# A two-layer transformer megakernel: second attention without masked query copies, queries ahead of keys, other fillers and shares

## The chip, the cores and the metric

One Trainium2 chip, eight cores on two dies. The program runs on all eight; a pair of cores takes one of the four sequences, each core 256 of its 512 tokens as its own outputs, and no core waits for another. The metric is the device time in microseconds of the slowest core.

## What is computed

Four layers, each with a residual sum and a layer norm behind it, on x of shape (4, 512, 128), float32:

```python
x = _layernorm(x + _L0_attn_ref(...))   # differential attention, 8 heads, 2 softmaxes each, RMS norm per head
x = _layernorm(x + _L0_ffn_ref(...))    # pattern layer: mean of gelu(x @ patterns), three top-k picks, one row per sequence
x = _layernorm(x + _L1_attn_ref(...))   # own layer norm, 16 heads of 8, rotary on 4 of the 8, softmax, projection, + X
x = _layernorm(x + _L1_ffn_ref(...))    # router, top 2 of 8 experts, squared relu, plus a shared expert
```

In the second attention scores = q k' / sqrt(8) over 512 keys for 16 heads; in the experts each of nine weight pairs gives `square(relu(x @ w_fc.T)) @ w_proj.T`, weighted per token.

## The kernel before

The code is written out by hand for five engines, with semaphores; each of the four layer functions returns one instruction stream for each engine, and the streams are joined in that order. TensorE (PE), VectorE (DVE), ScalarE (ACT), GpSimd (POOL) and SyncE (SP, which issues loads) each run their stream in order.

**Weights in chunks.** The experts' weights come as 18 chunks of 128 x 512 (two more hold the patterns). For each, `Cutter` (L145 to L165) has GpSimd make a high half (L155), scale the chunk (L158) and subtract (L161). `M.cuts` says which chunks are cut where: ten by the end of the first attention, chunks 10 and 11 behind the first pick, 12 and 13 behind the aggregate (`agg_c`), 14 behind the second norm, 15 once the queries and keys are split, 16 to 19 in the second attention. Four stages (`M.wst`) are loaded by SyncE as they come free (`load_chunks`, L137).

**Pattern layer.** A top-k is a ranking: for each block m of 128 values VectorE compares the earlier blocks (`beats_earlier`, L182 and L185) and the own block (`beats_own`, L190) with every value, ScalarE adds up (L199), and TensorE counts with matmuls against ones (`count`, L201 to L212, matmuls at L208). There are three rankings of 8, 4 and 8 blocks (`M.ranks`). Ahead of each count but the last TensorE executes filler matmuls on a constant tile (`warm`, L436 and L837), 2, 3 and 2 of them (`M.fill`). A pick on VectorE (L942, L943) waits for the count; then a kept product (L818) and a matmul that spreads its sum (L824).

**Second norm to second attention.** Normalized tokens are transposed (L870) into one bank, four fillers stand behind, ScalarE copies all 512 columns with scale and bias (L912), and TensorE projects keys (L875), queries (L877), values (L879), then 20 fillers and 6 more (L1136). VectorE multiplies by cosine and sine (`products`, L996), adds (`rotate`, L1001), ScalarE makes the float16 high halves (L915), VectorE the low ones (`low`, L1005). Keys come first everywhere. The halves are copied by DMA into the stacks `M.Q1` and `M.K1`, by SyncE (L810) and ScalarE (L918). In a stack each of four heads has a band of 32 partitions; the band's last row is free for the maxima.

**Second attention** (`layer1_attention`). Four groups g of four heads j. For each group, scores are computed twice: once with queries as rows (`score_max`, L1143, over 31 rows of the head's band) so that VectorE can take maxima (L1269), which are transposed (`turn_max`, L1152) and added to the queries' free row (L1275); and once transposed (`score_t`, L1163), for ScalarE's exponentials (L1241). For `score_t` GpSimd copies the group's queries four times, each copy multiplied by a 0/1 column that leaves one head (L1111), and the matmul contracts all 128 partitions:

```python
mm = pe.matmul(PS[:, 4 + n % 3, i * SQ:(i + 1) * SQ], M.K1[:, g, (first + i) * P:(first + i + 1) * P],
               M.Q1m[:, J * (g % 2) + j, :], start=True, stop=True)
```

`Plan1` sets the order of maxima and turns; score n waits for exponential n - 3. `product(k)` (L1182) multiplies exponentials by values into 32 output partitions for each head. After the last product the outputs are copied, transposed (L1225), divided (L1291, L1292), transposed again (L1230) and projected (L1233).

**Experts** (`layer1_experts`). 18 units u, two to a weight pair. `hidden(u)` is 6 matmuls (L1356 to L1360), `project(u)` 12 (L1375 to L1377), with hidden five units ahead. ScalarE does a relu (L1404), a float32 square (L1414) and a float16 square (L1415); for the units in `multiplied`, six of 18, VectorE does the float32 square (L1492). VectorE subtracts for the low half (L1501) and adds up (L1510). The logits (L1389) stand behind `hidden(0)`.

## Time and profile before

| what | us |
|---|---|
| median of three runs | 243.25 (242.49 to 246.11) |
| the profiled execution | 244.43 |
| span of its slowest core, first to last instruction | 242.8 |
| spans of the eight cores | 237.5 to 242.8 |
| busy: TensorE, VectorE, ScalarE, GpSimd | 201.4, 151.9, 147.1, 109.9 |

The profile is of the slowest core. A line of the timeline is: start, length, engine, source line, operation, output <- input, shape, how many were merged, and in brackets idle time of the engine ahead of it and what ended it. "PEclk" is the share of its full clock that TensorE was granted. Lengths of merged lines reach from the first one's start to the last one's end; a matmul's end includes its latency.

### The profile page before, as it was taken

Reading aid. Unit: us, or ns where it says so; the run is one execution under the profiler, and the core shown is the slowest. Engines: PE = TensorE matmul, PEld = TensorE weight load, DVE = VectorE, ACT = ScalarE, POOL = GpSimd, SP = SyncE. Lnnn points to the kernel's source line nnn. Section 1 sums busy time; section 2 is a strip of 40 time slices with the busy share of each in tenths; the row PEclk is TensorE's granted clock in tenths of the full one; section 3 lists DMA queues with packets and bytes.
Section 4 is the critical chain, followed back from the end, with each engine's and each line's share of the span. In section 5 each row is a group of like instructions: output and inputs, shape, how many; then the busy total and the mean of one; then the engine's idle time right before and its main releaser. Section 6 shows DMA issues by size and latency. Waiting matters only on the chain.

```text
span 242.8 us, 4765 instructions; the slowest of 8 cores (237.5 to 242.8 us)
## 1 busy us (share of the span) xinstructions
PE 201.4 (83%) x1354; PEld 105.8 (44%) x1354; DVE 151.9 (63%) x309; ACT 147.1 (61%) x342; POOL 109.9 (45%) x145
## 2 busy tenths in 40 slices
PE   6859679889789769889988975998889888899961
PEld 2222244333344335584542522453233334578951
DVE  0434759889987977175361566554987503389883
ACT  2337749998997993204763564410077773799990
POOL 1035556899999972833417070123176790000000
PEclk9967758999999999999999999899999999999999
DMA  5796731001010169861001111004100000000000
GB/s 132 191 241 149 227 120 45 3 5 39 1 46 0 45 142 308 225 192 43 1 1 47 43 43 46 0 0 145 41 1 1 3 3 0 0 3 1 4 0 22
DMA packets 18264, 15.54 MB, mean 64 GB/s; under 512 B 2880, under 2 KB 15168, under 8 KB 18240
## 3 DMA queue, kind: packets, MB, share of 16 engines
q1 hardware_dynamic: 17520, 14.66, 22.4%
q10 hardware_dynamic: 720, 0.59, 0.8%
q8 instruction: 11, 0.18, 0.3%
q14 instruction: 13, 0.11, 0.2%
HBM read 11.38 MB, written 0.13 MB: 47 GB/s over the span
## 4 chain that ended last, share of the span: by engine, by line
PE 42%; DVE 15%; issue 14%; POOL 14%; ACT 9%; DMA 3%; ACTq 1%; DVEq 1%; POOLq 0%; SPq 0%
POOL exp_ring L332 5%; POOL exp_ring L330 5%; PE PS L436 5%; PE PS L1182 3%; PE PS L392 3%; PE PS L1163 3%; DVE turned L1269 3%; PE PS L405 3%; PE PS L417 2%; DMA k_stack<-qk_parts 2%; ACT exp_ring L1415 2%; PE PS L837 2%; ACT exp_ring L1404 2%; DVE turned L190 1%; PE PS L396 1%
## 5 line engine op out<-in xcount | busy, mean ns | idle before, releaser
L661 DVE TENSOR_REDUCE neg_max<-PS 128x2 f32<-128x1024 f32 x32 | 38.0, 1213 | 7.9 <-PE PS L405 7.9
L332 POOL TENSOR_TENSOR exp_ring<-exp_ring 128x512 f32<-128x512 f32 x21 | 27.9, 1329 | 3.4 <-POOL exp_ring L330 0.5
L1241 ACT ACTIVATE exp_ring<-PS 128x512 f32<-128x512 f32 x32 | 17.1, 608 | 17.3 <-PE PS L1163 17.1
L405 PE MATMUL PS<-k_stack,q_stack 96*128 96x512 f16 x64 | 21.7, 434 | 7.0 <-ACT exp_ring L574 4.0
L417 PE MATMUL PS<-ident,exp_ring 128*128 128x128 f32 x128 | 21.0, 288 | 6.1 <-POOL exp_ring L332 4.0
L573 ACT ACTIVATE exp_ring<-PS,neg_max 128x512 f32<-128x512 f32 x32 | 22.4, 699 | 5.2 <-DVE neg_max L661 5.1
L417 PEld LDWEIGHTS PS<-ident,exp_ring 128*128 128x128 f32 x128 | 15.0, 147 | 19.5 <-issue 18.3
L436 PE MATMUL PS<-warm 128*128 128x512 f16 x72 | 21.5, 413 | 1.9 <-DVE warm L684 1.9
L271 ACT ACTIVATE turned<-PS 128x512 f32<-128x512 f32 x27 | 16.4, 609 | 10.6 <-PE PS L417 10.5
L1269 DVE TENSOR_REDUCE turned<-PS 128x2 f32<-128x1024 f32 x16 | 18.8, 1220 | 6.2 <-PE PS L1143 6.2
L574 ACT ACTIVATE exp_ring<-PS,neg_max 128x512 f32<-128x512 f32 x32 | 22.5, 702 | 0.0
L161 POOL TENSOR_TENSOR expert_halves<-w_stage,expert_halves 128x512 f16<-128x512 f32 x18 | 21.0, 1166 | 1.9
L155 POOL TENSOR_SCALAR expert_halves<-w_stage 128x512 f16<-128x512 f32 x18 | 11.1, 616 | 23.3 <-DVE qk_parts L1005 6.2
L330 POOL TENSOR_SCALAR exp_ring<-exp_ring,cc 128x512 f32<-128x512 f32 x21 | 14.9, 710 | 10.2 <-DVE cc L673 10.2
L837 PE MATMUL PS<-warm 128*128 128x512 f16 x74 | 19.3, 392 | 0.0
L405 PEld LDWEIGHTS PS<-k_stack,q_stack 96*128 96x128 f16 x64 | 5.4, 108 | 24.9 <-issue 24.2
L1375 PE MATMUL PS<-expert_halves,exp_ring 128*128 128x128 f16 x72 | 12.9, 219 | 2.3 <-DVE exp_ring L1501 2.3
L1501 DVE SCALAR_TENSOR_TENSOR exp_ring<-turned,exp_ring 128x512 f16<-128x512 f32 x18 | 12.3, 688 | 2.4 <-ACT exp_ring L1415 2.2
L429 PE MATMUL PS<-turned,V 128*64 128x512 f32 x48 | 12.9, 616 | 1.0 <-DVE rms L709 1.0
L158 POOL TENSOR_SCALAR w_stage<-w_stage 128x512 f32<-128x512 f32 x20 | 12.5, 627 | 2.4 <-POOL expert_halves L155 2.0
L1377 PE MATMUL PS<-expert_halves,exp_ring 128*128 128x128 f16 x72 | 12.9, 219 | 0.0
L1376 PE MATMUL PS<-expert_halves,exp_ring 128*128 128x128 f16 x72 | 12.9, 219 | 0.0
(240 smaller groups left out, 443.7 us busy)
## 6 DMA issues: line engine op xcount, KB each, us to landing
w_stage<-in_fcT SPq DMA_DIRECT2D x8, 256.0 KB, 2.8
k_stack<-in_piwT SPq DMA_DIRECT2D x1, 2048.0 KB, 10.4
w_stage<-in_prT SPq DMA_DIRECT2D x8, 256.0 KB, 2.9
k_stack<-qk_parts SPq DMA_DIRECT2D x7, 128.0 KB, 4.7
q_stack<-o_squared SPq DMA_DIRECT2D x6, 128.0 KB, 2.3
k_stack<-o_squared SPq DMA_DIRECT2D x6, 128.0 KB, 2.3
q_stack<-qk_parts SPq DMA_DIRECT2D x5, 128.0 KB, 4.8
w_stage<-in_patT SPq DMA_DIRECT2D x2, 256.0 KB, 6.0
```

Of the source, the lines that this page charges most:

```text
L161: nc.gpsimd.tensor_tensor(lo, w, hi, ALU.subtract).then_inc(M.cut, 1)
L330: nc.gpsimd.tensor_scalar(c, c, M.cc[:, n % 8:n % 8 + 1], 1.0, ALU.mult, ALU.mult).then_inc(weighed, 1)
L332: nc.gpsimd.tensor_tensor(a, a, c, ALU.add).then_inc(joined[1], 1)
L405: mm = pe.matmul(PS[:, bank + half, :], stack(M.Qs, g, 2 * j + half)[:, qt * P:(qt + 1) * P], stack(M.Ks, g, 2 * j + half), start=True, st ...
L417: mm = pe.transpose(PS[:, 6, kt * P:(kt + 1) * P], M.Pr[:, 2 * n % PRING, kt * P:(kt + 1) * P], M.ident[:])
L436: pe.matmul(PS[:, 7, :], M.warm[:, 0:P], M.warm[:], start=True, stop=True)
L573: nc.scalar.activation(out[0], PS[:, bank, :], ACT.Exp, bias=neg[0], accum_out=M.s1[:, qt, 2 * g + j:2 * g + j + 1])
L574: nc.scalar.activation(out[1], PS[:, bank + 1, :], ACT.Exp, bias=neg[1], accum_out=M.s2[:, n % 8:n % 8 + 1]).then_inc(exp_done, 1)
L661: nc.vector.tensor_reduce(M.nm0[:, n % 4, :], PS[:, bank:bank + 2, :], AX.X, ALU.max, negate=True).then_inc(maxed, 1)
L837: pe.matmul(PS[:, bank, :], M.warm[:, 0:P], M.warm[:], start=True, stop=True)
L1241: nc.scalar.activation(M.Pr[:, n % RING, :], PS[:, 4 + n % 3, :], ACT.Exp, scale=A.scale).then_inc(exp_done, 1)
L1269: nc.vector.tensor_reduce(cols, PS[:, bank:bank + 2, :], AX.X, ALU.max, negate=True).then_inc(freed, 1)
```

## The change

- `count` executes the filler ahead of the last block too; in the third ranking blocks 4 to 6 get one filler more.
- `M.cuts`: chunk 12 alone behind the aggregate, 13 behind the second norm, 14 once queries and keys are split, 15 to 19 in the second attention. The condition for each place stays.
- Transposes and the copy to `M.xT` go in two halves with one filler behind each (two instead of four); queries are projected from the first half, then keys; products, rotation, halves and the copies to the stacks take queries first.
- The masked copies, their semaphore, table and buffer go; `score_t` contracts the head's 32 partitions of both stacks and waits for the added maxima.
- The outputs of three groups are transposed ahead of the last product, and divided apart from those of the last group.
- `multiplied` goes from units 0, 4, 8, 11, 14, 17 to 0, 4, 7, 9, 11, 13, 15, 17; `hidden(1)` stands ahead of the logits.

```diff
@@ count
         out = M.PS[:, self.bank, 0:self.nt]
-        if m + 1 < self.nt:
-            filler()
+        filler()
         pe.wait_ge(M.masked, self.before + m + 1)
@@ layer0_patterns, sync
-        for done, dst, i, places in ((1, M.K1, 2, (0, 2)), (2, M.Q1, 0, (0, 1))):
+        for done, dst, i, places in ((1, M.Q1, 0, (0, 1)), (2, M.K1, 2, (0, 2))):
@@ layer0_patterns, tensor
         for m in range(NTO):
-            M.ranks[2].count(pe, M, m, lambda: warm(M.fill["compare"]))
+            M.ranks[2].count(pe, M, m, lambda: warm(M.fill["compare"] + (4 <= m < NTO - 1)))
...
-        for t in range(NT):
-            pe.wait_ge(xn, t + 1)
-            mm = pe.transpose(PS[:, 5, t * P:(t + 1) * P], M.xn[:, t, :], M.ident[:])
-        mm.then_inc(xnT, 1)
-        warm(M.fill["xnT"])
+        for half in range(2):
+            for t in range(NQ * half, NQ * (half + 1)):
+                pe.wait_ge(xn, t + 1)
+                mm = pe.transpose(PS[:, 5 - half, t * P:(t + 1) * P], M.xn[:, t, :], M.ident[:])
+            mm.then_inc(xnT, 1)
+            warm(M.fill["xnT"], 7)
         pe.wait_ge(xnT_c, 1)
         for n, w in enumerate((M.Win, M.WinR)):
+            pe.matmul(PS[:, 6, n * SQ:(n + 1) * SQ], w[:, 0:D], M.xT[:, 0:SQ], start=True, stop=True).then_inc(qkv, 1)
+        pe.wait_ge(xnT_c, 2)
+        for n, w in enumerate((M.Win, M.WinR)):
             pe.matmul(PS[:, n, :], w[:, D:2 * D], M.xT[:], start=True, stop=True).then_inc(qkv, 1)
-        for n, w in enumerate((M.Win, M.WinR)):
-            pe.matmul(PS[:, 6, n * SQ:(n + 1) * SQ], w[:, 0:D], M.xT[:, 0:SQ], start=True, stop=True).then_inc(qkv, 1)
@@ layer0_patterns, scalar
-        act.wait_ge(xnT, 1)
-        nc.scalar.activation(M.xT[:], PS[:, 5, :], ACT.Identity, scale=M.gb1[:, 0:1], bias=M.gb1[:, 1:2]).then_inc(xnT_c, 1)
-        for n, (src, i, width) in enumerate(((M.rk, 2, S), (M.rq, 0, SQ))):
+        for half in range(2):
+            act.wait_ge(xnT, half + 1)
+            cols = slice(half * SQ, (half + 1) * SQ)
+            nc.scalar.activation(M.xT[:, cols], PS[:, 5 - half, cols], ACT.Identity, scale=M.gb1[:, 0:1], bias=M.gb1[:, 1:2])\
+              .then_inc(xnT_c, 1)
+        for n, (src, i, width) in enumerate(((M.rq, 0, SQ), (M.rk, 2, S))):
...
-            dst, r = ((M.K1, 1), (M.Q1, 2))[n]
+            dst, r = ((M.Q1, 2), (M.K1, 1))[n]
@@ layer0_patterns, vector
         dve.wait_ge(qkv, 2)
+        products(0, M.rq, SQ, (PS[:, 6, 0:SQ], PS[:, 6, SQ:2 * SQ]))
+        rotate(0, M.rq)
+        dve.wait_ge(qkv, 4)
         products(1, M.rk, S, (PS[:, 0, :], PS[:, 1, :]))
-        rotate(0, M.rk)
-        dve.wait_ge(qkv, 4)
-        products(0, M.rq, SQ, (PS[:, 6, 0:SQ], PS[:, 6, SQ:2 * SQ]))
-        low(0, 3, M.rk, S)
-        rotate(1, M.rq)
+        low(0, 1, M.rq, SQ)
+        rotate(1, M.rk)
...
-        low(1, 1, M.rq, SQ)
+        low(1, 3, M.rk, S)
@@ layer1_attention, gpsimd
-        cutter, per = Cutter(nc, pool, M), NCHUNK - M.cuts[4] // 3
-
-        for g in range(W):
-            pool.wait_ge(freed, A.place[("turn", g)] + 1)
-            if g >= 2:
-                pool.wait_ge(st_ready, J * A.SPG * (g - 1))
-            for j in range(J):
-                nc.gpsimd.tensor_scalar(M.Q1m[:, J * (g % 2) + j, :], M.Q1[:, g, :], M.headrows[:, j:j + 1], 1.0, ALU.mult, ALU.mult)\
-                  .then_inc(spread, 1)
-            cutter.steps(M.cuts[4] + 3 * (per * g // W), M.cuts[4] + 3 * (per * (g + 1) // W))
+        Cutter(nc, pool, M).steps(M.cuts[4], 3 * NCHUNK)
@@ layer1_attention, tensor
-            if first == 0:
-                pe.wait_ge(spread, J * g + j + 1)
+            if first == 0 and j == 0:
+                pe.wait_ge(freed, A.place[("turn", g)] + 1)
             for i in range(2):
-                mm = pe.matmul(PS[:, 4 + n % 3, i * SQ:(i + 1) * SQ], M.K1[:, g, (first + i) * P:(first + i + 1) * P],
-                               M.Q1m[:, J * (g % 2) + j, :], start=True, stop=True)
+                mm = pe.matmul(PS[:, 4 + n % 3, i * SQ:(i + 1) * SQ], rows(M.K1, g, j, 32)[:, (first + i) * P:(first + i + 1) * P],
+                               rows(M.Q1, g, j, 32), start=True, stop=True)
...
+        def turn_outputs(first, last):
+            for t in range(NQ):
+                for w in range(first, last):
+                    mm = pe.transpose(PS[:, A.turned_bank(t), w * P:(w + 1) * P], M.o1[:, w, t * P:(t + 1) * P], M.ident[:])
+                mm.then_inc(oT, 1)
+
+        pe.wait_ge(freed, len(A.order))
+        pe.wait_ge(o_out, SPARE)
+        pe.wait_ge(spare_out, 1)
+        turn_outputs(0, W - 1)
         product(K - 1)
-
-
-        pe.wait_ge(spare_out, 1)
         pe.wait_ge(o_out, W - 1)
-        for t in range(NQ):
-            for w in range(W):
-                mm = pe.transpose(PS[:, t, w * P:(w + 1) * P], M.o1[:, w, t * P:(t + 1) * P], M.ident[:])
-            mm.then_inc(oT, 1)
+        pe.wait_ge(cx, NQ)
+        turn_outputs(W - 1, W)
         warm(7, M.fill["l1_divide"])
@@ Plan2
-        self.multiplied = [u for u in range(self.U) if u in (0, 4) or u >= 8 and u % 3 == 2]
+        self.multiplied = [u for u in range(self.U) if u in (0, 4) or u >= 7 and u % 2]
@@ layer1_experts, tensor
         hidden(0)
+        hidden(1)
         pe.wait_ge(xT_c, 1)
...
-        for u in range(1, A.LEAD):
+        for u in range(2, A.LEAD):
@@ build
-        M.cuts = (3 * 10, 3 * 12, 3 * 14, 3 * 15, 3 * 16)
+        M.cuts = (3 * 10, 3 * 12, 3 * 13, 3 * 14, 3 * 15)
...
-        M.fill = dict(start=6, tile=2, norm=16, x1=4, process=4, agg=4, norm2=11, xnT=4, compare=2, compare1=3, pick1=3, parts=2, spread=3, ffn_end=20,
+        M.fill = dict(start=6, tile=2, norm=16, x1=4, process=4, agg=4, norm2=11, xnT=1, compare=2, compare1=3, pick1=3, parts=2, spread=3, ffn_end=20,
```

TensorE at the end of the first ranking, before: `PS<-warm` are fillers, `PS<-ones,turned` counts, `kept_columns` the kept product.

```order
L436 MATMUL PS<-warm 128x512 x2
L208 MATMUL PS<-ones,turned 128x1 x6
L436 MATMUL PS<-warm 128x512 x2
L208 MATMUL PS<-ones,turned 128x1 x15
L818 MATMUL PS<-k_stack,kept_columns 32x512 x8
L837 MATMUL PS<-warm 128x512 x2
```

The same place after the change:

```order
L435 MATMUL PS<-warm 128x512 x2
L207 MATMUL PS<-ones,turned 128x1 x6
L435 MATMUL PS<-warm 128x512 x2
L207 MATMUL PS<-ones,turned 128x1 x7
L435 MATMUL PS<-warm 128x512 x2
L207 MATMUL PS<-ones,turned 128x1 x8
L817 MATMUL PS<-k_stack,kept_columns 32x512 x8
L836 MATMUL PS<-warm 128x512 x2
```

Two fillers now stand between the seven and the eight last counts. The second ranking has three more in the same way.

TensorE from the second norm to the first scores, before: `PS<-ident,o` are the transposes, `x_transposed` is in the projections of keys (512 columns) and queries (256).

```order
L837 MATMUL PS<-warm 128x512 x11
L870 MATMUL PS<-ident,o 128x128 x4
L837 MATMUL PS<-warm 128x512 x4
L875 MATMUL PS<-x_transposed,q_stack 128x512 x2
L877 MATMUL PS<-x_transposed,q_stack 128x256 x2
L879 MATMUL PS<-q_stack,x_transposed 128x128 x4
L837 MATMUL PS<-warm 128x512 x20
L1136 MATMUL PS<-warm 128x512 x6
```

After:

```order
L836 MATMUL PS<-warm 128x512 x11
L870 MATMUL PS<-ident,o 128x128 x2
L836 MATMUL PS<-warm 128x512
L870 MATMUL PS<-ident,o 128x128 x2
L836 MATMUL PS<-warm 128x512
L875 MATMUL PS<-x_transposed,q_stack 128x256 x2
L878 MATMUL PS<-x_transposed,q_stack 128x512 x2
L880 MATMUL PS<-q_stack,x_transposed 128x128 x4
L836 MATMUL PS<-warm 128x512 x20
L1136 MATMUL PS<-warm 128x512 x6
```

The transposes are split by a filler, and queries stand ahead of keys.

TensorE at the end of the second attention, before: `k_stack` marks scores, `exp_ring,V` a product, `ident,turned` transposes.

```order
L1182 MATMUL PS<-exp_ring,V 32x256 x8
L1163 MATMUL PS<-turned,k_stack 128x256 x8
L1182 MATMUL PS<-exp_ring,V 32x256 x8
L1163 MATMUL PS<-turned,k_stack 128x256 x2
L1182 MATMUL PS<-exp_ring,V 32x256 x8
L1225 MATMUL PS<-ident,turned 128x128 x8
L1136 MATMUL PS<-warm 128x512 x5
L1230 MATMUL PS<-ident,turned 128x128 x2
```

After:

```order
L1182 MATMUL PS<-exp_ring,V 32x256 x8
L1163 MATMUL PS<-qk_parts,k_stack 128x256 x8
L1182 MATMUL PS<-exp_ring,V 32x256 x8
L1163 MATMUL PS<-qk_parts,k_stack 128x256 x2
L1222 MATMUL PS<-ident,turned 128x128 x6
L1182 MATMUL PS<-exp_ring,V 32x256 x8
L1222 MATMUL PS<-ident,turned 128x128 x2
L1136 MATMUL PS<-warm 128x512 x5
L1236 MATMUL PS<-ident,turned 128x128 x2
```

Six of the eight transposes moved ahead of the last product.

## Rows read from the trace of the kernel before

**Rows 1.** Windows view: us, busy (x instructions) of PE, PEld, DVE, ACT, POOL, then PEclk
```profile
150.40:154.10 3.70, 3.16 (x23) 1.59 (x24) 1.28 (x5) 0.28 (x1) 0.51 (x1) 0.54 0.00 0
168.30:201.20 32.90, 29.49 (x250) 11.62 (x250) 20.59 (x21) 17.47 (x35) 20.01 (x33) 1.00 0.05 15
211.30:235.30 24.00, 22.05 (x287) 19.63 (x285) 19.94 (x50) 24.00 (x48) 0.00 (x0) 1.00 0.01 2
```

**Rows 2.** Timeline of PE, last counts of the first ranking: start, us, what
```profile
126.94 0.52 PE L208 MATMUL PS<-ones,turned 128*128 128x1 f16 x15
```

**Rows 3.** Timeline of PE, end of the second ranking
```profile
135.43 0.81 PE L837 MATMUL PS<-warm 128*128 128x512 f16 x3
136.08 0.32 PE L208 MATMUL PS<-ones,turned 128*128 128x1 f16 x7
```

**Rows 4.** Third ranking: groups by line and form (first and third ranking), timeline of DVE, POOL
```profile
L190 DVE SCALAR_TENSOR_TENSOR turned<-turned,actsum,q_stack 128x128 f16<-128x128 f32 x8 | 2.8, 349 | 6.0 <-ACT turned L635 6.0
L190 DVE SCALAR_TENSOR_TENSOR turned<-turned,o,q_stack 128x128 f16<-128x128 f32 x8 | 4.4, 551 | 0.1
...
143.45 1.26 POOL L161 TENSOR_TENSOR expert_halves<-w_stage,expert_halves 128x512 f16<-128x512 f32 x1
143.62 1.23 DVE L190 SCALAR_TENSOR_TENSOR turned<-turned,o,q_stack 128x128 f16<-128x128 f32 x1
```

**Rows 5.** Timeline of PE behind the third ranking
```profile
150.41 0.90 PE L818 MATMUL PS<-q_stack,kept_columns 128*32 128x128 f32 x16 [0.70 <-DVE kept_columns L943]
151.84 0.77 PE L824 MATMUL PS<-o,q_stack 128*128 128x128 f32 x2 [0.53 <-ACT o L905]
```

**Rows 6.** Timeline from the projections to the first scores; DMA issues (KB, us to landing)
```profile
160.02 1.03 PE L877 MATMUL PS<-x_transposed,q_stack 128*128 128x256 f32 x4
160.29 1.41 DVE L996 SCALAR_TENSOR_TENSOR o_squared<-PS,q_stack,qk_parts 128x512 f32<-128x512 f32 x2 [3.45 <-PE PS L875]
165.25 1.16 SPq L810 DMA_DIRECT2D qk_parts<-qk_parts  x2
168.26 0.39 PE L1143 MATMUL PS<-k_stack,qk_parts 31*128 31x512 f16 x2 [0.71 <-DMA qk_parts<-qk_parts]
...
k_stack<-qk_parts ACTq DMA_DIRECT2D x1, 128.0 KB, 2.3
```

**Rows 7.** Second attention: group of GpSimd's copies, then timeline of the second group
```profile
L1111 POOL TENSOR_SCALAR turned<-qk_parts,q_stack 128x256 f16<-128x256 f16 x16 | 7.4, 477 | 10.9 <-DVE qk_parts L1275 10.9
...
180.76 0.40 PE L1143 MATMUL PS<-k_stack,qk_parts 31*128 31x512 f16 x4
181.42 1.29 PE L1163 MATMUL PS<-turned,k_stack 128*128 128x256 f16 x6 [0.26 <-POOL turned L1111]
183.96 0.83 PE L1163 MATMUL PS<-turned,k_stack 128*128 128x256 f16 x6
184.14 2.36 DVE L1269 TENSOR_REDUCE turned<-PS 128x2 f32<-128x1024 f32 x2 [0.53 <-PE PS L1143]
...
187.78 2.36 DVE L1269 TENSOR_REDUCE turned<-PS 128x2 f32<-128x1024 f32 x2 [0.96 <-PE PS L1143]
```

**Rows 8.** Timeline of the end of the second attention
```profile
199.07 1.99 PE L1182 MATMUL PS<-exp_ring,V 128*32 128x256 f32 x16
199.29 0.60 ACT L1241 ACTIVATE exp_ring<-PS 128x512 f32<-128x512 f32 x1 [0.53 <-PE PS L1163]
201.69 1.06 PE L1225 MATMUL PS<-ident,turned 128*128 128x128 f32 x8 [0.63 <-ACT turned L1245]
203.67 0.41 PE L1230 MATMUL PS<-ident,turned 128*128 128x128 f32 x2
```

**Rows 9.** Timeline of ACT in the experts
```profile
211.28 0.60 ACT L1404 ACTIVATE exp_ring<-PS 128x512 f32<-128x512 f32 x1 [0.54 <-PE PS L1360]
214.40 0.64 ACT L1414 ACTIVATE turned<-exp_ring 128x512 f32<-128x512 f32 x1
214.92 0.64 ACT L1415 ACTIVATE exp_ring<-exp_ring 128x512 f16<-128x512 f32 x1
```

More of the change, by code:

```diff
@@ L1053, in out_bank, with turned_bank, spare_bank @@
         return 2 - self.bank(("turn", self.W - 1)) if g == self.SPARE else 7
+    def turned_bank(self, t):
+        return self.bank(("turn", self.W - 1)) + t
+    def spare_bank(self, t):
+        return self.out_bank(self.SPARE) + t
 class Norm:
@@ L1256, in scalar @@
             act.wait_ge(cxT, t + 1)
-            nc.scalar.activation(M.cxT[:, t, :], PS[:, 2 + t, 0:P], ACT.Copy).then_inc(cxT_c, 1)
+            nc.scalar.activation(M.cxT[:, t, :], PS[:, A.spare_bank(t), 0:P], ACT.Copy).then_inc(cxT_c, 1)
         norm.roots(act)
@@ L1287, in vector, with divide @@
         link = Links(dve, own)
-        for t in range(NQ):
-            dve.wait_ge(oT, t + 1)
-            heads = PS[:, t, :].rearrange("p (h e) -> p h e", e=32)
-            link(nc.vector.reciprocal(M.rden[:, t, :], heads[:, :, DH1]))
-            nc.vector.tensor_tensor(M.cx[:, t, :].rearrange("p (h e) -> p h e", e=DH1), heads[:, :, 0:DH1],
-                                    over(M.rden[:, t, :], DH1), ALU.mult).then_inc(cx, 1)
+        def divide(first, last, before):
+            own_heads, own_dims = slice(J * first, J * last), slice(J * first * DH1, J * last * DH1)
+            for t in range(NQ):
+                dve.wait_ge(oT, before + t + 1)
+                heads = PS[:, A.turned_bank(t), :].rearrange("p (h e) -> p h e", e=32)[:, own_heads, :]
+                link(nc.vector.reciprocal(M.rden[:, t, own_heads], heads[:, :, DH1]))
+                nc.vector.tensor_tensor(M.cx[:, t, own_dims].rearrange("p (h e) -> p h e", e=DH1), heads[:, :, 0:DH1],
+                                        over(M.rden[:, t, own_heads], DH1), ALU.mult).then_inc(cx, 1)
+        divide(0, W - 1, 0)
+        divide(W - 1, W, NQ)
         dve.wait_ge(doubled, 3)
@@ L1645, in build @@
         M.bqk, M.bv, M.bo, M.gb1 = qs.take([4]), qs.take([D]), qs.take([D]), qs.take([2])
-        M.rT, M.tri, M.headrows = qs.take([NE]), qs.take([NE * NE]), qs.take([4])
+        M.rT, M.tri = qs.take([NE]), qs.take([NE * NE])
         parts = Arena(qk[:].rearrange("p a b c d -> p (a b c d)").bitcast(F32))
@@ L1685, in build @@
         M.negm = t1.take([2 * NQ, P]).rearrange("p (b q) c -> p b q c", q=NQ)
-        M.Q1m = t1.take([2 * 4, SQ], F16)
         att1 = layer1_attention(nc, M)
```

10 lines of the change are left out of this document (4 added, 6 removed).

## The prediction

> **What bounds the kernel now.** I read the mean clock and span of each core, then the page, then the chain that ended last, then the timeline stage by stage. No single engine bounds the kernel; each stage has its own. In the windows view [rows 1] TensorE's granted clock is 0.54 in the 3.7 us behind the third ranking, and 1.00 in the second attention (168.3 to 201.2) and in the experts (211.3 to 235.3). In the experts ScalarE is busy 24.00 us of 24.00: that stage is its sum. In the second attention no engine is full, so order and waits set the pace.
>
> In the first two rankings TensorE itself is late: its last counting matmuls have no idle time noted ahead of them [rows 2, 3]. In the third, VectorE is last, and its comparisons beside GpSimd's work are stretched [rows 4]. Between the second norm and the second attention the last link is the copy of the turned queries into the stack [rows 6].
>
> **The change part by part.** Durations are from the profiled execution: 244.43 us in all, of which 242.8 are the span and 1.6 lie around it. The median of the three runs is 243.25, so 1.2 us less; I make the sum as a difference and take it from the median.
>
> *Fillers ahead of the last count.* Three fillers back to back take 0.81 us and a lone one about 0.38, so a further one costs (0.81 - 0.38)/2 = 0.215 us [rows 3]. First ranking: two more in front of the last eight counts, on an engine that is late [rows 2]: +0.43. Second: three more, again late [rows 3]: +0.65. Nothing hides them, since the pick waits for the count. In the third, VectorE's last comparison of earlier blocks takes over a microsecond and TensorE waits there; three plus two added fillers, 1.1 us, fit beneath. I take 0 (bounds 0 and +0.4). Sum: +1.08.
>
> *Fewer chunks in the pattern layer.* GpSimd's second chunk behind the aggregate leaves the third ranking. Its subtraction of 1.26 us from 143.45 ends at 144.71, the comparison that started at 143.62 ends at 144.85: it took 1.23 us where such a one takes 0.35 [rows 4]. The eight such comparisons of the third ranking take 4.4 us, those of the first 2.8 [rows 4]. The difference, 1.6, is the gain if the chunk causes it, and 0 if something else does. I take -1.6: only comparisons that start beside GpSimd are long. The chunk moves into the attention, where GpSimd has five instead of four, but no masked copies: 16 copies of 7.4 us in all go [rows 7], and a chunk comes, whose longest piece is the 1.26 above. Its work then ends far ahead of the experts.
>
> *Clock behind the third ranking.* TensorE idles there before the count and the pick, then runs at 0.54 [rows 1]. The pair of matmuls of row sums takes 0.77 us [rows 5]; a pair of the same shape at full clock takes 0.41 [rows 8]. That is 0.36, and the kept product before it, 0.90 us [rows 5], should lose 0.3. The added fillers and the shorter comparisons close the idle time ahead of the last count, but not that of the pick. -0.65 if the clock holds, 0 if it doesn't; I take -0.5.
>
> *Queries ahead of keys.* The projections of the keys reach VectorE at 160.29, and it was idle before. Behind the products of keys (1.41 us [rows 6]) stand their rotation, products of queries, low keys and rotation of queries. With queries first, from half the tokens, their products and rotation fall into VectorE's idle time; the keys arrive some 0.2 later, at about 160.5: the first half of the tokens is turned and copied about 0.6 sooner than all of them, and the query matmuls, 1.03 us with their last one's latency [rows 6], some 0.85 in a queue, go ahead. From there: products to 161.9, low queries 0.4, rotation of keys 0.7, ScalarE's copy 0.6: SyncE issues the keys at about 163.7, where the last issue pair began at 165.25 [rows 6]. The low keys leave ScalarE's queue at 164.5, and such a transfer takes 2.3 us [rows 6]: about 167.1 to 167.3 for the first scores, which started at 168.26 [rows 6]. -1.0 (bounds -0.4, if SyncE's next chunk, which now need not wait, slows the keys, and -1.3, where TensorE's 26 fillers end).
>
> *No masked copies.* In the second group TensorE waits 0.26 for GpSimd's first copy and is then paced by them: six score matmuls take 1.29 us, where a queue of six takes 0.83 [rows 7]. Without it the first three scores are some 0.6 earlier. What is late next is VectorE: it idled 0.53 before the reduction at 184.14 and 0.96 before that at 187.78 [rows 7]. The first falls away, the second by a half (an idle time remains, as the bank of the added maxima must come free): about 0.8 at the last addition. In the last group the loop of exponential, score and product has its old length. Scores now have the same 32 row mode as those for the maxima beside them: I take 0.2 for each of two groups. -1.2 (bounds -0.5 and -2.7).
>
> *Outputs turned early.* Eight transposes take 1.06 us [rows 8], so the six that now stand ahead of the last product take 0.8. That product could start at 199.07 and had to wait for its last exponential, which starts at 199.29 and takes 0.60; it ended at 201.06 [rows 8]. With the six before it, its queue of matmuls starts at 199.87 and the last four come 0.4 later: +0.4. Behind it two transposes stand for eight and two short divisions for two long ones, and the five fillers start 0.65 sooner: -0.6. Together -0.2 (bounds +0.4 and -0.6).
>
> *Experts.* A square on ScalarE takes 0.52 from its start to the next [rows 9]. Twelve such squares become ten: -1.04. VectorE gets two multiplications of 0.6; it was busy 19.94 of 24.00 [rows 1], so they fit. The second hidden part ahead of the logits removes the wait of 0.54 before ScalarE's second relu [rows 9], but the exponential of the logits comes later: -0.35, two thirds of the wait. TensorE was busy 22.05 of 24.00 [rows 1] and allows this. -1.35 (bounds -0.6, if VectorE's tail is the end, and -1.6).
>
> Sum: +1.08 - 1.6 - 0.5 - 1.0 - 1.2 - 0.2 - 1.35 = -4.8. From the median: 238.5; from the profiled execution 239.6.
>
> The Trainium skill, "TensorEngine Tiling (Array Packing)", Key Properties, says that a change of tiling mode drains TensorE and that tiles in different row groups run side by side. The trace agrees: four matmuls of 512 columns in four row groups take 0.40 us together [rows 7]. By that rule the scores could overlap too; that is the first rival, whose price comes from rows.
>
> The Trainium skill, "SBUF — State Buffer", SBUF: two separate sides, says that a VectorE operation with two SBUF inputs and GpSimd exclude each other for a whole instruction. It speaks against one place: the query rotation, now at about 159.6, falls on GpSimd's subtraction after the norm. By it the rotation would end near 160.2, still ahead of the keys, and the sum stays; by the rows it is the same.
>
> **The rivals.** *Packed scores.* If scores of neighbouring heads overlap and modes change less, the attention gains up to its bound, 1.5 more: 237.0. For it: 0.40 us for four [rows 7]. Against it: two matmuls of one head share a row group, and the scores wait for exponentials.
>
> *Given back.* VectorE and the exponentials keep their rhythm (attention -0.5), the clock falls all the same (0), the keys' transfers collide (-0.4), and the comparisons stay half stretched (-0.8): +1.08 - 0.8 - 0.4 - 0.5 - 0.2 - 1.35 = -2.2: 241.1. For it: the idle times of 0.5 to 1.0 lie in several engines at once [rows 7].
>
> *The change doesn't do what it says in the pattern layer.* The comparisons are as long without GpSimd beside them: only -1.6 falls away, 240.1. Against it: their coincidence [rows 4].
>
> *Slower.* TensorE's granted clock falls in the second attention, since a score now feeds 32 rows instead of 128 and six transposes wait in line. The pair above took 0.77 against 0.41, so 1.88 times; TensorE is busy 29.49 us of 32.90 [rows 1]. If half of it is on the path, the whole stretch costs 0.88 x 14.7 = 13, so the point from which it decides is a low clock in 0.37 of it; in half of it, +6.5: 245.0. Against it: the 31-row matmuls there run at 1.00 [rows 1].
>
> **How the numbers follow.** Forecast 0.52 (its own range 237.5 to 239.6), packed scores 0.19, given back 0.15, comparisons unchanged 0.10, slower 0.04. The range that leaves out no more than two in ten goes from 236.4 to 241.0. Two per cent, about what a measurement of this kernel can tell from no change, is 4.87 us, so the line is at 238.4, close to the forecast. Faster by more: half of the forecast's 0.52 and packed scores' 0.19, together 0.45, and 0.03 for sums of favourable bounds: 0.48. Slower by more: 0.02. Same: 0.50. The predicted time is the forecast's, 238.5.
>
> **What would show it.** First ranking 0.4 and second 0.65 longer; the comparisons of the third all at 0.35; granted clock near 1.00 behind it; first scores for the maxima 1.0 nearer to the second norm; no idle time of TensorE for GpSimd in the attention; last product ending 0.4 later after its last exponential; ScalarE full in the experts for about 22.7 us. The forecast is wrong if the attention is not about 1.2 shorter from first score to last exponential, if the filler matmuls hide, or if the clock falls in the attention.

## The result, and the profile after

Over 20 executions of each kernel in turn the changed one took 252.35 us in the median (244.45 to 262.17), the kernel before 243.82. The ratio of comparable executions is 1.0099, 95% interval [1.0053, 1.0145]: about 1% slower. These medians are over all executions, 13 of 20 of them above 250 us after and 2 of 20 before; here and below a ratio (always to the kernel before) leaves out the slow executions, in most of which cores were held at a lower clock (0.81 in the windows), and every window below is from a core that stands at 1.00 ahead of its stretch. The profiled execution took 244.45, its slowest core 242.9, no more than the one before (244.43 and 242.8). The forecast was 238.5 with a range of 236.4 to 241.0: wrong in size and in sign.

I read the mean clocks first. They were 0.955 to 0.982 before; now they are lower on every core:

```profile
core 0: 236.4 us, clock 0.950
...
core 3: 242.4 us, clock 0.930
core 4: 242.9 us, clock 0.923
core 5: 242.8 us, clock 0.916
```

The windows view of core 4 says where: of the six stretches below, one behind the third ranking, four in the second attention and one in the experts, only those in the attention are below 1.00. Columns as in [rows 1]; the one behind the bracket of POOL is the granted clock.

```profile
150.30:153.00 2.70, 1.55 (x9) 0.53 (x6) 1.94 (x11) 1.17 (x3) 0.00 (x0) 1.00 0.00 0
172.00:176.00 4.00, 3.38 (x26) 1.53 (x30) 3.79 (x4) 3.53 (x7) 3.54 (x6) 0.86 0.00 0
176.00:180.00 4.00, 3.61 (x33) 1.17 (x28) 2.09 (x3) 2.09 (x4) 3.56 (x6) 0.50 0.02 4
192.00:196.00 4.00, 3.12 (x30) 0.86 (x24) 0.21 (x1) 2.07 (x4) 0.00 (x0) 0.50 0.00 0
196.00:200.00 4.00, 3.12 (x24) 0.86 (x21) 0.21 (x1) 2.07 (x4) 0.00 (x0) 0.50 0.01 4
211.50:235.20 23.70, 22.61 (x298) 20.76 (x295) 21.06 (x53) 23.62 (x48) 0.00 (x0) 1.00 0.01 2
```

Before, the clock was 1.00 from 168.3 to 201.2 [rows 1], and the same windows of the other seven cores said so too. After, all eight cores have a stretch at 0.50 between their first and last exponential: 1.2 GHz, the lower of the two levels.

Since the cores differ in when they start a stage, I measured stages by marks in the timeline (the start of a pick, of the first products, and so on) and took the median over eight cores:

| stage | before | after | difference | forecast |
|---|---|---|---|---|
| first norm to first pick | 16.35 | 16.78 | +0.43 | +0.43 |
| first to second pick | 8.94 | 9.59 | +0.65 | +0.65 |
| second to third pick | 13.31 | 11.66 | -1.65 | -1.6 |
| third pick to the sum ahead of the second norm | 2.50 | 2.36 | -0.14 | -0.5 |
| normalized to first reduction of scores | 13.15 | 11.87 | -1.28 | -1.0 |
| that to the first exponential | 7.78 | 7.67 | -0.1 | 0 |
| first to last exponential | 23.35 | 27.24 | +3.9 | -1.2 |
| last exponential's end to copy of the last output | 1.27 | 2.26 | +1.0 | +0.4 |
| that copy to the norm's statistics | 4.48 | 3.94 | -0.54 | -0.6 |
| first relu to last square's end | 25.18 | 23.67 | -1.51 | -1.35 with the next |
| that to the last statistics | 3.08 | 3.40 | +0.32 | |

All but the second attention's exponentials and last output comes to -3.8 us. Those cost +4.9 and turn it into +1.1. The ratio says +2.4 (1.0099 times 243.82). The table takes the median of the cores and the metric the slowest one, and from first to last exponential the cores now take 26.40 to 30.93 where they took 23.34 to 23.36 before; how much of the other 1.3 lies there is not shown. The timeline of the second attention on core 4:

```profile
185.74 1.07 PE L1182 MATMUL PS<-exp_ring,V 128*32 128x256 f32 x16
...
186.75 0.59 PE L1163 MATMUL PS<-qk_parts,k_stack 32*128 32x256 f16 x6
188.72 0.66 PE L1152 MATMUL PS<-ident,turned 128*128 128x128 f32 x2 [1.38 <-DVE turned L1275]
...
193.21 0.58 PE L1163 MATMUL PS<-qk_parts,k_stack 32*128 32x256 f16 x2 [0.88 <-ACT exp_ring L1247]
193.72 1.93 PE L1182 MATMUL PS<-exp_ring,V 128*32 128x256 f32 x16
...
197.59 1.93 PE L1182 MATMUL PS<-exp_ring,V 128*32 128x256 f32 x16
...
199.99 1.54 PE L1222 MATMUL PS<-ident,turned 128*128 128x128 f32 x6
201.46 1.42 PE L1182 MATMUL PS<-exp_ring,V 128*32 128x256 f32 x16
```

The reader is to see two things. A product is unchanged by the edit, yet takes 1.93 instead of 1.07 once the clock is at 0.50, so the loop from product to product is 3.87 long (193.72 to 197.59). And at full clock six 32 row scores take 0.59 where six of 128 rows took 0.83 [rows 7]: they do overlap. GpSimd no longer stands in a bracket of TensorE, on any core. The change did what it says; that its scores took the clock with them is what the experiments have to show.

### The profile page after: what moved, and what is told of

Same layout as the page of the kernel before. It is cut to its first block, busy times and chain, and to the rows that moved or that the text cites. A ratio compares the mean times of both kernels' runs of the same rounds, so it can differ in the third digit from the quotient of the medians.

```text
span 242.9 us, 4764 instructions; the slowest of 8 cores (236.4 to 242.9 us)
## 1 busy us (share of the span) xinstructions
PE 202.2 (83%) x1362; PEld 105.9 (44%) x1362; DVE 150.9 (62%) x315; ACT 145.5 (60%) x341; POOL 103.1 (42%) x129
## 4 chain that ended last, share of the span: by engine, by line
PE 47%; issue 14%; POOL 14%; DVE 12%; ACT 9%; DMA 2%; DVEq 1%; ACTq 0%; POOLq 0%
PE PS L836 6%; POOL exp_ring L331 5%; POOL exp_ring L329 5%; PE PS L1182 5%; PE PS L435 4%; PE PS L391 4%; DVE turned L1275 3%; PE PS L1163 3%; DMA k_stack<-qk_parts 2%; PE PS L416 2%; ACT exp_ring L1418 1%; PE PS L395 1%; PE PS L404 1%; PE PS L1136 1%; ACT exp_ring L1429 1%
## 5 line engine op out<-in xcount | busy, mean ns | idle before, releaser
L416 PE MATMUL PS<-ident,exp_ring 128*128 128x128 f32 x128 | 20.3, 282 | 6.4 <-POOL exp_ring L331 4.1
L404 PE MATMUL PS<-k_stack,q_stack 96*128 96x512 f16 x64 | 19.6, 397 | 5.7 <-ACT exp_ring L573 3.8
L435 PE MATMUL PS<-warm 128*128 128x512 f16 x74 | 22.0, 411 | 1.9 <-DVE warm L683 1.9
L836 PE MATMUL PS<-warm 128*128 128x512 f16 x80 | 21.3, 400 | 0.0
L1163 PE MATMUL PS<-qk_parts,k_stack 32*128 32x256 f16 x64 | 10.4, 339 | 4.0 <-ACT exp_ring L1247 3.8
L1388 PE MATMUL PS<-expert_halves,exp_ring 128*128 128x128 f16 x72 | 12.8, 219 | 1.0 <-DVE exp_ring L1515 0.8
L1182 PE MATMUL PS<-exp_ring,V 128*32 128x256 f32 x128 | 13.2, 553 | 0.0
L391 PE MATMUL PS<-x_transposed,Wqk 128*128 128x512 f32 x16 | 10.4, 799 | 3.1 <-DVE o_squared L654 2.2
```

Source lines behind the costliest of these rows:

```text
L404: mm = pe.matmul(PS[:, bank + half, :], stack(M.Qs, g, 2 * j + half)[:, qt * P:(qt + 1) * P], stack(M.Ks, g, 2 * j + half), start=True, st ...
L416: mm = pe.transpose(PS[:, 6, kt * P:(kt + 1) * P], M.Pr[:, 2 * n % PRING, kt * P:(kt + 1) * P], M.ident[:])
L435: pe.matmul(PS[:, 7, :], M.warm[:, 0:P], M.warm[:], start=True, stop=True)
L836: pe.matmul(PS[:, bank, :], M.warm[:, 0:P], M.warm[:], start=True, stop=True)
L1182: mm = pe.matmul(PS[32 * j:32 * j + 32, A.out_bank(g), 0:SQ], M.V[:, kt, 32 * h:32 * h + 32], M.Pr[:, (J * k + j) % RING, i * SQ:(i + 1) * ...
```

## The experiments

Unless it is said otherwise, what is given of cores, clock and stages is of one profiled execution of each kernel. "First to last exponential" is from the start of the first to the end of the last. Theory A: scores that feed 32 rows lower TensorE's granted clock. Rivals: the order, the missing waits or the early turning do (B); the row groups cost time by themselves, at full clock (C); and, later, TensorE's longer idle time does (D).

**1. Masked copies back, all else as changed.**

```diff
-                mm = pe.matmul(..., rows(M.K1, g, j, 32)[:, (first + i) * P:(first + i + 1) * P], rows(M.Q1, g, j, 32), ...)
+                mm = pe.matmul(..., M.K1[:, g, (first + i) * P:(first + i + 1) * P], M.Q1m[:, J * (g % 2) + j, :], ...)
```

> The changed kernel with one part undone: GpSimd's sixteen masked copies are back and a score matmul feeds 128 rows again; order, fillers, queries first, early turning and experts stay as changed. Theory A (matmuls that feed 32 rows lower TensorE's granted clock in the second attention): the clock is 1.00 there on all cores, the stretch from first to last exponential returns from 27.2 to 23.0-23.6 us, the last product from 1.9 to about 1.1, and the whole is 239 to 240.5, a ratio of 0.98 to 0.99 to the kernel before. Rival B (the early turning, the order or something else of the change lowers the clock): the clock stays at 0.5 to 0.8 there and the time near 245.

Measured: 240.93 us (median), ratio 0.9825 [0.9667, 0.9983]. Clock 1.00 in every window of 4 us from 168 to 208 on all eight cores, first to last exponential 23.35, last output 1.26. As theory A has it.

**2. The changed program with 128 rows for each score.**

```diff
-                mm = pe.matmul(..., rows(M.K1, g, j, 32)[:, ...], rows(M.Q1, g, j, 32), ...)
+                mm = pe.matmul(..., M.K1[:, g, ...], M.Q1[:, g, :], ...)
```

> The changed kernel with its program, waits and order word for word, only that a score matmul contracts all 128 rows of the stacks of keys and queries in place of its head's 32 rows (so a score is the sum over the four heads of a group, with the scale of the exponential divided by eight to keep it in range: the output is not the reference's). No masked copies, no wait for GpSimd. Theory A: the clock is 1.00 in the second attention, first to last exponential takes 22.2 to 23.5, the whole 238 to 240. Rival B (clock falls through missing waits, order, early turning): as the changed kernel, 27 us and clock 0.5 to 0.8. If Rival C (the row groups cost time by themselves, by draining, at full clock) held, this would be faster too but the changed kernel's matmuls would not show a clock below 1.00.

Measured: 240.45, ratio 0.976 [0.9628, 0.9893]; clock 1.00 on all cores; first to last exponential 22.28 to 22.29 on every one. Order, waits, fillers and early turning are those of the changed kernel, so B falls. C falls with it as the cause: nothing but the rows fed (and the scale of the exponential) differs here, and the lost time comes with a low clock, not at full clock. What the row groups do cost at full clock is seen in experiment 4. The stretch on core 4:

```profile
169.25:191.53 22.28, 20.04 (x207) 9.43 (x207) 13.17 (x15) 17.40 (x34) 7.63 (x10) 1.00 0.01 2
```

**3. The kernel before with 32 row scores and nothing else.** The edit is the reverse of the first one.

> The kernel before with one part of the change done alone: no masked copies, score matmuls of 32 rows, the wait on the addition of the maxima. Theory A: the clock falls to 0.5 to 0.9 in the second attention, first to last exponential goes from 23.4 to 26.5-27.5, and the whole is 246 to 249, a ratio of 1.015 to 1.025. Rival B (another part of the change lowers the clock): clock 1.00, 22.2 to 23.4 us, the whole 242 to 243.

Measured: 250.05, ratio 1.0134 [1.0054, 1.0213], a little under the range expected. First to last exponential 26.4 to 27.9 on seven cores; on core 6, where the clock fell for a short time only, 23.7. Windows of core 4:

```profile
172.00:180.00 8.00, 6.72 (x61) 2.63 (x64) 5.87 (x7) 5.60 (x11) 5.14 (x7) 0.79 0.00 1
180.00:188.00 8.00, 5.47 (x67) 2.63 (x63) 6.64 (x7) 5.87 (x13) 0.00 (x0) 0.98 0.01 3
188.00:200.00 12.00, 10.24 (x79) 3.11 (x82) 0.85 (x2) 5.73 (x11) 0.00 (x0) 0.50 0.01 1
```

**4. The changed kernel with a filler of 256 columns ahead of every pair of scores.**

```diff
+            pe.matmul(PS[:, 4 + n % 3, 0:256], M.warm[:, 0:P], M.warm[:, 0:256], start=True, stop=True)
             for i in range(2):
```

> The changed kernel with its scores of 32 rows kept, and one filler matmul of 128 rows and 256 columns ahead of each of the 32 pairs of scores, in their own bank (0.11 us each at full clock, 3.4 us in all on TensorE). Theory A: the added work of all rows holds the clock up, at 0.9 to 1.00 in the second attention, and first to last exponential is 24 to 25.5 in spite of the added work; the whole is 241 to 243. If the clock falls for another reason: the added work comes on top, first to last exponential 28 to 30, the whole above 246.

Measured: 255.52, ratio 1.0245 [1.0116, 1.0374]. A miss. On cores 1 and 7 the clock held throughout, yet first to last exponential took 27.08, about 4.7 more than the kernels without fillers whose clock held: TensorE has no idle time left (core 1, first row below). The fillers cost more than the 3.4 us that I had given them. On the other four cores that came in at 1.00 the clock fell all the same: on cores 5 and 6 once (28.6; core 5 is the second and third row), on cores 0 and 4 for 20 and 41 us (35.5 and 43.6; core 4 is the last row). More work of all rows didn't repair it.

```profile
168.00:196.00 28.00, 27.93 (x239) 10.96 (x237) 14.80 (x15) 17.76 (x33) 8.99 (x12) 1.00 0.01 2
...
168.00:172.00 4.00, 3.57 (x21) 1.34 (x21) 3.13 (x5) 1.47 (x3) 3.39 (x6) 1.00 0.00 0
172.00:176.00 4.00, 4.00 (x31) 1.52 (x29) 2.71 (x3) 2.46 (x5) 3.70 (x5) 0.77 0.01 2
...
172.00:216.00 44.00, 44.00 (x236) 13.81 (x235) 13.52 (x15) 19.46 (x34) 7.61 (x10) 0.53 0.00 1
```

Why a filler costs so much stands in the timeline of core 1, at full clock:

```profile
182.77 0.28 PE L1162 MATMUL PS<-warm 128*128 128x256 f16 x1
182.99 0.39 PE L1164 MATMUL PS<-qk_parts,k_stack 32*128 32x256 f16 x2
183.31 0.28 PE L1162 MATMUL PS<-warm 128*128 128x256 f16 x1
```

From filler to filler, with a pair of scores between, it is 0.54. Three matmuls of this width that all have 128 rows start 0.11 apart (one takes 0.28 alone, six take 0.83 [rows 7]), 0.32 in all. So each change between 128 and 32 rows adds about 0.1: a cost of the row groups at full clock, paid twice for each filler.

**5, 6 and 9. One, two or three heads of each group from 32 rows, the others from masked copies.**

```diff
+                keys, queries = (rows(M.K1, g, j, 32), rows(M.Q1, g, j, 32)) if j < 2 else (M.K1[:, g, :], M.Q1m[:, J * (g % 2) + j, :])
```

> The kernel of the first experiment (masked copies back), with the first head of each group of four scored from its 32 rows, without copy and wait; GpSimd makes 12 copies instead of 16. So 16 of 64 score matmuls feed 32 rows. Theory A with a dose (what lowers the clock is how much of TensorE's work in a stretch feeds few rows): with a quarter of the scores the clock stays at 1.00 on most cores, and as TensorE no longer waits for the first copy, first to last exponential lies between 22.3 (no waits) and 23.35 (all copies): 22.5 to 23.0; the whole 238 to 239.5. If any 32 row scores lower the clock: 25 to 27 there and 242 or more.

> As the one before with the first two heads of each group scored from 32 rows: 32 of 64 score matmuls, 8 copies. Dose theory: an intermediate case; the clock falls on some of the eight cores in some stretches (0.5 to 1.0), first to last exponential 22.4 on cores where it holds and 24 to 26 where it falls. If the clock only cares whether every score is of 32 rows: 22.4 on all cores.

> The kernel of the first experiment with three heads of each group scored from their 32 rows and one from a masked copy: 48 of 64 score matmuls feed 32 rows. Dose theory (the clock held on all cores with 16 and with 32 of them and fell on all cores with 64): it falls on some cores here, below 1.00 in at least one stretch of two or more cores; first to last exponential 22.4 where it holds, 23 to 26 where it falls. Rival (one masked copy per group is enough): 1.00 everywhere and 22.3 to 22.5.

Measured, first to last exponential: 22.65 to 22.81 with one head, 22.45 to 22.48 with two, clock 1.00 on all cores in both. I had expected the clock to fall on some cores with two; it didn't. With three, 22.35 to 22.40 on six cores, and 23.67 and 23.73 on cores 3 and 1, where it fell once early in the attention. Their times were 243.27, 248.8 and 247.8 us in the median of 4, 2 and 2 executions, the lowest 237.46, 237.04 and 237.85; that is too few to say more. Core 1 with three heads:

```profile
168.00:172.00 4.00, 3.04 (x20) 0.98 (x18) 3.68 (x5) 0.65 (x2) 1.77 (x4) 1.00 0.02 4
172.00:176.00 4.00, 3.68 (x28) 1.42 (x28) 3.11 (x4) 2.90 (x6) 1.56 (x3) 0.77 0.23 68
```

**10. Scores of 64 rows.** Two heads' sum, the changed kernel otherwise.

> The changed kernel with all 64 score matmuls contracting 64 rows, two heads' sum (the scale of the exponential divided by eight; the output is not the reference's), no copies. If the rows that are fed count, this is half way, as the half and half mixture was: clock 1.00 on most or all cores, 22.3 to 22.6 us from first to last exponential. If any use of row groups for every score lowers the clock: 0.5 to 0.9, 25 to 28.

Measured: 22.50 to 22.64 on six cores at 1.00; 23.89 and 23.99 on two, where the clock fell once. Between the two extremes, as the mixtures are. Time 243.84, two executions.

**13 and 14. Rows or idle time?** In the changed kernel TensorE is busy for 0.80 of the stretch on the cores that lose least, in the second experiment for 0.90 (20.04 of 22.28). So less work and fewer rows came together. The mixture of two heads speaks against D already: TensorE is busy for 18.78 of its 22.46 us (0.84), no more than in the changed kernel from 168 to 180 us on core 0 (10.05 of 12.00, 0.84), and it kept 1.00 on all cores. Experiment 13 gives all four heads of a group the same 32 rows (`rows(M.K1, g, 0, 32)`), experiment 14 is the second with every other value matmul left out.

> The changed kernel with every score matmul on the same 32 rows (the first head's of the group, for all four heads; the output is not the reference's), so that no two of them lie in different row groups and none can overlap: TensorE is then as long busy as with 128 rows, about 0.89 of the stretch at full clock. Theory A (rows fed): the clock falls as in the changed kernel, to 0.5 to 0.9 on most cores, first to last exponential 25 us or more. Rival D (the overlap of packed matmuls leaves TensorE idle for longer, 0.80 of the stretch busy instead of 0.90, and that lowers the clock): 1.00 and 22.3 to 22.6.

> The kernel with scores of all 128 rows (as the second experiment) with every second value matmul of the products left out, 64 of 128 (outputs are summed over half of the keys), so TensorE is idle for longer than in the changed kernel: about 16 us busy of 22, a share near 0.72. Theory A (rows fed by the scores): the clock stays at 1.00 on most cores, first to last exponential 21.5 to 22.3. Rival D (idle time of TensorE): it falls to 0.5 to 0.9, first to last exponential 23 or more.

Measured: with the same 32 rows for all heads the clock fell to 0.50 on both cores that came in at 1.00 (4 and 5), and first to last exponential took 26.54 and 26.40. It fell to 0.50 on the other six too, from 0.81. The timeline of core 4, with two rows at full clock and one behind the fall, and its windows:

```profile
179.95 1.07 PE L1182 MATMUL PS<-exp_ring,V 128*32 128x256 f32 x16
...
180.96 0.82 PE L1163 MATMUL PS<-qk_parts,k_stack 32*128 32x256 f16 x6
...
184.15 1.94 PE L1182 MATMUL PS<-exp_ring,V 128*32 128x256 f32 x16
```

```profile
168.00:180.00 12.00, 10.55 (x112) 5.03 (x113) 10.47 (x11) 9.04 (x19) 8.24 (x11) 1.00 0.01 3
180.00:196.00 16.00, 14.68 (x105) 6.22 (x108) 3.88 (x8) 8.16 (x16) 0.00 (x0) 0.58 0.00 1
```

Six scores take 0.82, as long as with 128 rows, so nothing overlaps; TensorE was busy for 10.55 of the 12.00 us ahead of the fall, 0.88; the kernel before, with 29.49 of 32.90 busy, 0.90, kept 1.00 [rows 1]. TensorE can also be compared right ahead of a fall. The first two rows are the last 4.00 us ahead of the fall in the changed kernel (core 0) and in experiment 13 (core 4); the third is where the kernel of experiment 12 below, with half of its scores at 32 rows, is busy least (core 4):

```profile
178.06:182.06 4.00, 2.09 (x30) 0.86 (x26) 3.58 (x3) 3.24 (x7) 0.00 (x0) 1.00 0.00 0
...
178.63:182.63 4.00, 2.92 (x36) 1.36 (x30) 3.53 (x3) 3.15 (x7) 0.00 (x0) 1.00 0.00 0
...
182.90:186.90 4.00, 2.39 (x29) 1.08 (x28) 1.17 (x2) 3.23 (x7) 1.69 (x5) 1.00 0.00 0
```

The clock fell behind 2.92 us of work and stayed at 1.00 behind 2.39. Rival D, in which overlap and idle time are what matters, falls. Experiment 14 tells less than I wanted: the stretch shrank with the work (20.2 us, 17.65 of them busy on core 4, 0.87 instead of the 0.72 expected); its clock stayed at 1.00 on all six cores that came in at 1.00.

**7. GpSimd's chunk back beside the third ranking**, on the kernel of experiment 1: `M.cuts` with 14, 15, 16 for 13, 14, 15.

> The kernel of the first experiment with GpSimd's schedule of chunks as in the kernel before, so its second chunk behind the aggregate stands beside the third ranking again. My theory (only comparisons beside GpSimd are long): second to third pick goes from 11.66 back to 13.2 or 13.3, with at least one comparison above 1.2 us. Rival (something else of the change shortened them): stays at 11.7.

Measured, in one execution: 13.31 to 13.32 on all eight cores, the length before. GpSimd's last subtraction and VectorE's comparison beside it, which is done 0.14 after it, on core 4, and the next of its kind:

```profile
144.06 1.27 POOL L161 TENSOR_TENSOR expert_halves<-w_stage,expert_halves 128x512 f16<-128x512 f32 x1
...
144.23 1.24 DVE L190 SCALAR_TENSOR_TENSOR turned<-turned,o,q_stack 128x128 f16<-128x128 f32 x1
...
145.72 0.34 DVE L190 SCALAR_TENSOR_TENSOR turned<-turned,o,q_stack 128x128 f16<-128x128 f32 x1
```

In the changed kernel all eight of them take 0.35 on core 4, as the group says that answers to [rows 4]:

```profile
L190 DVE SCALAR_TENSOR_TENSOR turned<-turned,o,q_stack 128x128 f16<-128x128 f32 x8 | 2.8, 346 | 0.1
```

**8. Outputs turned late again**, on the kernel of experiment 1: `turn_outputs` and `divide` once, for all four groups, behind `product(K - 1)`.

> The kernel of the first experiment with the outputs turned and divided after the last product, all at once, as in the kernel before. From the last exponential's end to the copy of the last output: if the six early transposes delayed the last product by 0.4 it falls from 1.26 to about 0.9; if they fit into idle time it stays at 1.26. From that copy to the first sum of the norm: back from 3.93 to 4.4 or 4.5. Net 0.1 to 0.6 slower.

Measured: the last output's copy 1.27 after the last exponential (1.26 with early turning), the rest 4.48 instead of 3.93. In the kernel of experiment 1 (first fence) and in this one (second), core 4, both with their last exponential:

```profile
192.62 0.82 PE L1232 MATMUL PS<-ident,turned 128*128 128x128 f32 x6
193.37 1.33 PE L1192 MATMUL PS<-exp_ring,V 128*32 128x256 f32 x16
...
192.93 0.60 ACT L1257 ACTIVATE exp_ring<-PS 128x512 f32<-128x512 f32 x1 [0.53 <-PE PS L1173]
```

```profile
191.59 1.99 PE L1192 MATMUL PS<-exp_ring,V 128*32 128x256 f32 x16
...
191.81 0.60 ACT L1254 ACTIVATE exp_ring<-PS 128x512 f32<-128x512 f32 x1 [0.53 <-PE PS L1173]
```

The last exponential ends at 193.53 and 192.41; the product 1.17 later in both. A product in one queue takes 1.07, so begun at 193.37 it would be done at 194.44, before the chain of the last exponential at 194.70.

**11. Keys first again, and the squares of the kernel before**, two stages apart, on the kernel of experiment 1.

> The kernel of the first experiment with two parts undone that lie in stages of their own. Keys projected and rotated first again, from all the tokens at once: second norm to first score for the maxima back from 11.9-12.0 to 13.1 or 13.2 (products of keys at 4.65, then 8.5). Squares divided between ScalarE and VectorE as in the kernel before, while the second hidden part stays ahead of the logits: if twelve squares instead of ten cost ScalarE 0.52 each, first relu to last square's end goes from 23.66 to 24.7; the remaining 0.5 to the 25.18 of the kernel before is then the wait ahead of the second relu. If the squares were hidden it stays near 23.7.

Measured: normalized to first reduction 13.10 to 13.16 on cores 2, 3 and 6, as before; 13.65 to 13.95 on the other five. On core 4, one of these, the DMA view has the keys' copies at 3.3 and 3.5 us to landing where they took 2.1 and 2.3; what slowed them is open. Squares: 24.70 instead of 23.66, so two of them are worth 1.04, and the remaining 0.48 to 25.18 belongs to the second hidden part ahead of the logits. VectorE's tail went back from 3.40 to 3.08.

**12. The best of these.** Two heads from 32 rows and two from masked copies, and no filler ahead of the last count in the first two rankings:

```diff
-        filler()
+        if m + 1 < self.nt or self is M.ranks[2]:
+            filler()
```

> The kernel of the half and half mixture (first two heads of a group from 32 rows, two from masked copies), with the filler matmuls ahead of the last count left out again in the first two rankings and kept in the third. First norm to first pick 16.35, first to second pick 8.94, so 1.08 less than with them; clock 1.00 in the second attention. Against the kernel before the stages sum to -1.65 (third ranking), -1.3 (queries first), -0.9 (attention), -0.55 (early turning), -1.2 (experts), together -5.6: 238, a ratio of 0.972 to 0.982.

Measured: ratio 0.9745 [0.9674, 0.9816], in the range expected. The three executions that count for it took 235.44, 237.79 and 237.84, the 238 expected; the median of all seven is 240.47 against 242.93. By its ratio it is faster than the kernel before, and the changed one was slower than that. Stages 16.35, 8.94, 11.66, attention 22.46, clock 1.00 on all cores. On core 1, a group whose scores come from both kinds, with nothing waited for on GpSimd ahead of the first two:

```profile
172.16 0.38 PE L1177 MATMUL PS<-qk_parts,k_stack 32*128 32x256 f16 x4
172.47 0.39 PE L1177 MATMUL PS<-turned,k_stack 128*128 128x256 f16 x2
```

## Why the prediction was wrong

**The step that failed** is "No masked copies", -1.2, and in it the assumption that the attention keeps its clock. I had the right mechanism as the rival on the slower side, and gave it 0.04. Its reason "against" was the row of the 31 row matmuls for the maxima running at 1.00; but in the kernel before those stood beside 64 score matmuls of 128 rows, and a neighbour's clock says nothing of a stretch in which the scores too feed 32. At full clock the step's size was nearly right, in part by luck: experiment 2 has -1.06 from first to last exponential. Of the -1.2, 0.8 were for VectorE's waits and 0.4 for scores in the same 32 row mode as their neighbours. Experiment 2 has no such mode and gained 1.06 without it, and the mixture of three heads, at 22.35 to 22.40, gained no more: the first part was larger, and the second does not show. The clock then cost 27.24 - 22.29 = 4.95 in that stretch and 1.0 behind it, 5.9 in all. Over the stretch it is 0.57 to 0.80 on the eight cores, 0.74 in the median: low for half of the time. For a low clock in half of the stretch the rival had +6.5 and 245.0; 1.0099 times 243.82 is 246.2.

The Trainium skill, "TensorE: Matmul & The Clock Gate", Part 1, explains the lower level by TensorE's idleness. By that rule neither this change nor experiment 13 should have lost its clock, since TensorE did not stand idle ahead of the fall: it was busy for 2.09 of the last 4.00 us here (core 0) and 2.92 there, and experiment 12 kept 1.00 behind 2.39. The measurement decides, and here the rows that the scores feed did it.

**Packed scores** (0.19) came true in the matmuls and not in the time. Six scores in 0.59 instead of 0.83 agrees with the Trainium skill, "TensorEngine Tiling (Array Packing)", Key Properties, that tiles in different row groups run side by side, and with experiment 13, where one row group takes 0.82. But experiment 2, without overlap, is 22.29 and the three-head mixture, with it, 22.35 to 22.40, so the overlap bought nothing there. That it lies beside waits for exponentials and maxima is my reading; no run has all scores at 32 rows and the clock at 1.00 throughout.

**Fillers ahead of the last count**, +0.43, +0.65 and 0: measured so, and the first two given back by experiment 12. The 0 is in experiment 7, where the third ranking has the added fillers and takes 13.31 as before.

**Fewer chunks**, -1.6: -1.65, and experiment 7 takes it back. "Comparisons unchanged" falls.

**Clock behind the third ranking**, -0.5: -0.14. Between 140 and 156 us all eight cores had a period at 0.50 before (core 5 two), and six of eight after, each at another place: the added fillers did not hold the clock. It costs 0.3 where it meets the kept product and the matmul behind it: from third pick to sum four cores take 2.65 or more before, the others 2.35, and three take 2.60 to 2.65 after. On core 4 it lay in the third ranking instead (0.50 from 140.8 to 144.2 us), whose pick comes 12.62 behind the second there and 11.66 on the other seven; that is why its row above shows 1.00 behind the ranking. The core of [rows 1, 5] was the worst, with 2.90. I priced all cores by its rows.

**Queries ahead of keys**, -1.0: -1.28, at the bound I had named (-1.3, where the fillers end); the first score stands right behind them on core 4.

```profile
162.27 1.46 PE L1136 MATMUL PS<-warm 128*128 128x512 f16 x6
163.87 0.39 PE L1143 MATMUL PS<-k_stack,qk_parts 31*128 31x512 f16 x2
```

**Outputs turned early**, -0.2 as +0.4 - 0.6. The second was right (-0.54). The first was wrong at full clock, where it measured 0, since the last product's queue of 1.07 ends before its last exponential is worked off (experiment 8). I added four matmuls behind the exponential instead of comparing two ends. In the changed kernel it is +1.0 all the same, from the clock: six transposes take 1.54 instead of 0.82, and the product behind them starts at 201.46, 0.65 after the last exponential's end.

```profile
200.21 0.60 ACT L1247 ACTIVATE exp_ring<-PS 128x512 f32<-128x512 f32 x1 [1.80 <-PE PS L1163]
203.06 0.38 ACT L1251 ACTIVATE turned<-PS 128x256 f32<-128x256 f32 x1 [2.25 <-PE PS L1182]
```

**Experts**, -1.35: -1.19 (two squares -1.04, the second hidden part -0.48 instead of -0.35, VectorE's tail +0.32, which I had in the bounds only).

**Given back** (0.15) named attention, clock, keys and comparisons; only its clock term, 0, came near (-0.14).

## What to carry to other kernels

A change that makes TensorE's matmuls smaller in rows can cost more than the waits that it removes, if the clock of the stretch hangs on those matmuls; keep a part of them on all rows, here half, and both gains stay. Work added to keep an engine busy can cost more than its own length: a filler of 0.11 with two changes of rows around it took 0.3. A helper engine's work that makes an operand full may be what holds the clock. Price a stage by all cores' rows, and a step at the end of a chain by comparing two ends, not by adding.

## What the runs showed of the hardware

TensorE's clock fell to 1.2 GHz on all eight cores, though it was busy for four fifths of the stretch, when all 64 score matmuls fed 32 rows; with 48 of them, or with all at 64 rows, it fell once on two of eight cores, with 32 or 16 of them on none, each in one profiled execution (with 32 in two). It fell too with no overlap between the matmuls (experiment 13), and on four of the six cores that came in at 1.00 with fillers of all rows ahead of each pair of scores (experiment 4). A change between matmuls of 128 and of 32 rows added about 0.1 us at full clock (experiment 4). Which other work of TensorE in the stretch could hold it, beside scores of more rows, is open.
